# Norm and router of 14 token tiles inside the last attention stage, and the gates' search over two experts

### What does this kernel compute?

```python
x = x + _L0_xattn_ref(_layernorm(x), ctx_1024, Wq, Wk, Wv, Wo)       # 16 heads of 64, context of 1601 rows
x = x + _L0_ffn_ref(_layernorm(x), gate_weight, W1, b1, W2, b2, Ws1, bs1, Ws2, bs2)
x = x + _L1_xattn_ref(_layernorm(x), ctx_1024, ...)
x = x + _L1_ffn_ref(_layernorm(x), ...)

def _layernorm(x, eps=1e-05):
    m = mean(x); v = var(x)
    return (x - m) / sqrt(v + eps)

def _L0_ffn_ref(x, ...):                     # 2048 tokens, 8 experts, F = 512
    scores = softmax(xf @ gate_weight.T).T                    # 8 x 2048
    vals, idx = top_k(scores.reshape(-1), 4096)               # over all experts and tokens together
    gate = zeros(8, 2048).at[idx // 2048, idx % 2048].add(vals)
    h = gelu(einsum('sd,edf->esf', xf, W1) + b1)
    y = einsum('esf,efd->esd', h, W2) + b2
    out = einsum('es,esd->sd', gate, y)
    return out + gelu(xf @ Ws1 + bs1) @ Ws2 + bs2
```

### Which lines change?

Of the expert layer's preparation, the norm of 14 of 16 tiles, their transposes and their router logits go into the last stage of the first attention, as items: statistics by one pass (bn_stats, bn_aggr) on VectorE, the root, the scaling and the copies on ScalarE, transposes and 42 matmuls on TensorE. The shared expert's weights are loaded and split there, too, on GpSimd. The last two tiles are done at the start of the expert layer, between the first up-products (after steps 1 and 2). The search's constants are set at the kernel's start. A round of the search comes every third half step from half step 10 on, so the search reaches over the steps of two experts, and expert 1's results are kept without gates and multiplied by them during expert 2. GpSimd makes the low parts for 24 steps (before: 16), VectorE the rest. The loads of the weights of experts 1 and 2 are issued before the gates. Four experts are unrolled (before: two).

The diff, cut to its core:

```diff
+            slots[10].append((STAGES, "mw", 0))
+            for n in range(7):
+                slots[26 + 2 * n].append((STAGES, "stat", n))
+            for n in range(2):
+                slots[39 + n].append((STAGES, "aggr", n))
+            slots[46].append((STAGES, "rstd", 0))
+            for t in range(14):
+                slots[50 + t if t < 8 else 58 + t].append((STAGES, "scale", t))
+            for g, slot in enumerate((58, 62, 74, 78)):
+                slots[slot].append((STAGES, "mT", g))
+            for g, slot in enumerate((66, 69, 81, 85)):
+                slots[slot].append((STAGES, "ml", g))
...
+        m_raw = c_nat[:, 8:12, :].rearrange("p c d -> p (c d)")
+        def m_tiles(g):
+            return range(4 * g, min(4 * g + 4, READY))
+        def m_xn(t):
+            return c_nat[:, t % 8, :]
...
+                for rows, w in moe_small:
+                    sp.dma_start(m_small[rows, :], w).then_inc(m_small_loaded, 16)
+                sp.wait_ge(hi_done, 13 * (B - 1) + 4)
+                sp.wait_ge(col_done, 2 * B)
+                sp.dma_start(m_raw, ws1).then_inc(m_w_loaded, 16)
+                sp.wait_ge(m_w_split, 2)
+                sp.dma_start(m_raw.rearrange("p (k d) -> p k d", d=D), ws2.rearrange("(k p) d -> p k d", p=P))\
+                  .then_inc(m_w_loaded, 16)
...
+            def split_expert(W, n):
+                pool.wait_ge(m_w_loaded, 16 * (n + 1))
+                nc.gpsimd.tensor_copy(W[0][:, :], m_raw).then_inc(m_w_split, 1)
+                pool.wait_ge(m_w_split, 2 * n + 1)
+                nc.gpsimd.tensor_tensor(W[1][:, :], m_raw, f32(W[0][:, :]), ALU.subtract).then_inc(m_w_split, 1)
...
+                    if c == STAGES - 1 and j in (9, 16):
+                        split_expert(M.W1 if j == 9 else M.W2, j != 9)
...
+                elif kind == "mw":
+                    pe.wait_ge(m_small_loaded, 16 * len(moe_small))
+                    last = nc.tensor.transpose(out[:, 0:M.ROWS], m_small[:, :], ident[0:M.ROWS, 0:M.ROWS])
+                elif kind == "mT":
+                    tiles = m_tiles(i)
+                    pe.wait_ge(m_scaled, tiles[-1] + 1)
+                    for t in tiles:
+                        last = nc.tensor.transpose(out[:, t % 4 * P:(t % 4 + 1) * P], m_xn(t), ident[:, :])
+                elif kind == "ml":
+                    taken(pe, None, use_of(the_plan(None, STAGES - 1), STAGES, "mT", i))
+                    taken(pe, None, use_of(the_plan(None, STAGES - 1), STAGES, "mw", 0))
+                    E = M.gwT[0].shape[1]
+                    for t in m_tiles(i):
+                        part, cols = out[:, t % 4 * E:(t % 4 + 1) * E], slice(t * P, (t + 1) * P)
+                        nc.tensor.matmul(part, M.xT[0][:, cols], M.gwT[0][:, :], start=True, stop=False)
+                        nc.tensor.matmul(part, M.xT[0][:, cols], M.gwT[1][:, :], start=False, stop=False)
+                        last = nc.tensor.matmul(part, M.xT[1][:, cols], M.gwT[0][:, :], start=False, stop=True)
...
+                if kind == "scale":
+                    if i == 0:
+                        act.wait_ge(m_factors, 1)
+                    if i >= 8 and i % 4 == 0:
+                        filled(act, None, use_of(the_plan(None, STAGES - 1), STAGES, "mT", i // 4 - 2))
+                    nc.scalar.activation(m_xn(i), XS[:, i, :], ACT.Identity, bias=m_shift[:, i:i + 1],
+                                         scale=m_stats[:, i, 1:2]).then_inc(m_scaled, 1)
...
+                elif kind == "mT":
+                    w = len(m_tiles(i)) * P
+                    nc.scalar.activation(M.xT[0][:, i * 512:i * 512 + w], X[:, bank, :w], ACT.Copy).then_inc(m_hi_done, 1)
...
+                    if c == STAGES - 1 and j == 10:
+                        act.wait_ge(m_var, 2)
+                        nc.scalar.activation(m_stats[:, :, 1], m_stats[:, :, 1], ACT.Sqrt, bias=eps[:, :]).then_inc(m_std, 1)
...
+                elif kind == "stat":
+                    if i == 0:
+                        taken(dve, None, use_of(the_plan(None, STAGES - 2), STAGES - 2, "proj", 0))
+                    for t in (2 * i, 2 * i + 1):
+                        nc.vector.bn_stats(m_parts[:, t, :], XS[:, t, :]).then_inc(m_parts_done, 1)
+                elif kind == "aggr":
+                    if i == 0:
+                        dve.wait_ge(m_parts_done, READY)
+                    for t in range(i * HALF, (i + 1) * HALF):
+                        last = nc.vector.bn_aggr(m_stats[:, t, :], m_parts[:, t, :])
+                    last.then_inc(m_var, 1)
+                elif kind == "rstd":
+                    dve.wait_ge(m_std, 1)
+                    dve.wait_ge(m_var, 2)
+                    link(nc.vector.reciprocal(m_stats[:, :, 1], m_stats[:, :, 1]))
+                    nc.vector.scalar_tensor_tensor(out=m_shift[:, :], in0=m_stats[:, :, 0], scalar=-1.0,
+                                                   in1=m_stats[:, :, 1], op0=ALU.mult, op1=ALU.mult).then_inc(m_factors, 1)
+                elif kind == "mT":
+                    w = len(m_tiles(i)) * P
+                    cols = slice(i * 512, i * 512 + w)
+                    dve.wait_ge(m_hi_done, i + 1)
+                    nc.vector.tensor_tensor(M.xT[1][:, cols], X[:, bank, :w], f32(M.xT[0][:, cols]), ALU.subtract)\
+                      .then_inc(bank_free[bank], 1)
+                elif kind == "ml":
+                    n = len(m_tiles(i))
+                    E = M.gwT[0].shape[1]
+                    filled(dve, None, use)
+                    nc.vector.tensor_copy(M.logits[:, 4 * i:4 * i + n, :],
+                                          X[:, bank, 0:n * E].rearrange("p (t e) -> p t e", e=E)).then_inc(bank_free[bank], 1)
...
+    ROUNDS = MOE_ROUNDS
+    B2 = FC * (E + 1)
+    LATE = slice(TILES - 2, TILES)
+    NORMED, LOGITS = 3, 5
+    ROUND_AT = [10 + 3 * r for r in range(ROUNDS)]
+    TIES, GATES = ROUND_AT[-1] + 3, ROUND_AT[-1] + 5
+    POOL_CUTS = STEPS + 8
+    RAW_AT = range(6, 10)
...
-            with eng.Fori(0, E // 2 - 1) as it:
-                for c in (2, 3):
+            for c in range(4):
+                body(None, c)
+            with eng.Fori(0, E // 2 - 2) as it:
+                for c in (4, 5):
                     body(it, c)
             body(None, E)
...
-            load_weights(0, ws1, ws2)
-            load_weights(1, w1[0, :, :], w2[0, :, :])
+            for c in (1, 2):
+                load_weights(c, w1[c - 1, :, :], w2[c - 1, :, :])
             sp.wait_ge(gateT_done, 1)
             sp.dma_start(gate_dram, gateT[:, :]).then_inc(gate_stored, 16)
             sp.wait_ge(gate_stored, 16)
...
                 e = at(it, 2, c)
-                load_weights(c + 1, w1[e, :, :], w2[e, :, :])
+                if it is not None or c > 1:
+                    sp.wait_ge(w_split, at(it, 8, 4 * c - 4))
+                    load_weights(c + 1, w1[e, :, :], w2[e, :, :])
                 if it is not None or c > 1:
                     sp.wait_ge(y_taken, at(it, 2 * TG, c * TG))
+                if it is None and c == 2:
+                    sp.wait_ge(raw_scaled, TG)
...
-                    for k in range(STEPS):
+                if c < 2:
+                    for k in range(max(0, min(STEPS, POOL_CUTS - c * STEPS))):
                         cut(nc.gpsimd, pool, it, c, k)
-                        if k in SPLITS:
-                            split(it, c + 1, SPLITS.index(k))
-                elif c < E:
+                if 0 < c < E:
                     for n in range(2):
                         split(it, c + 1, n)
-                for tg in range(TG):
-                    if c > 0:
+                if it is None and c == 2:
+                    for tg in range(TG):
+                        cols = acc[:, tg * 512:(tg + 1) * 512]
+                        pool.wait_ge(raw_scaled, tg + 1)
+                        nc.gpsimd.tensor_tensor(cols, cols, raw_y[:, tg, :], ALU.add).then_inc(added, 1)
+                if c >= 2:
+                    for tg in range(TG):
                         cols = acc[:, tg * 512:(tg + 1) * 512]
                         pool.wait_ge(y_taken, at(it, 2 * TG, c * TG + tg + 1))
-                        if c > 1:
-                            pool.wait_ge(added, at(it, 2 * TG, (c - 2) * TG + tg + 1))
+                        pool.wait_ge(added, at(it, 2 * TG, (c - 2) * TG + tg + 1))
                         nc.gpsimd.tensor_tensor(cols, cols, gated[:, tg % 2, :], ALU.add).then_inc(added, 1)
             for n in range(2):
-                split(None, 0, n)
+                split(None, 1, n)
             experts(pool, body)
...
+            def late_transposes():
+                pe.wait_ge(xn_ready, 2)
+                for t in range(2):
+                    last = nc.tensor.transpose(R[:, 1, t * P:(t + 1) * P], xn[:, t, :], ident[:, :])
                 last.then_inc(xT_filled, 1)
...
+            def late_logits():
+                pe.wait_ge(xT_done, 1)
```

(180 more changed lines are left out.)

80 lines of the change are left out of this document (27 added, 53 removed).

### What does the profiler show before the change?

The page is one execution under the profiler, slowest core; times in us unless marked ns, Lnnn a source line. Parts: engine busy times, 40 slices in busy tenths (PEclk is TensorE's granted clock), DMA queues, the critical chain, the costliest instruction groups (busy, mean ns, idle before and its releaser), DMA issues. The chain is left out here.

```text
span 2108.1 us, 35352 instructions
## 1 busy us (share of the span) xinstructions
PE 1979.0 (94%) x10757; PEld 1452.6 (69%) x10757; DVE 1682.4 (80%) x4041; ACT 1065.8 (51%) x1494; POOL 1187.1 (56%) x646
## 2 busy tenths in 40 slices
PE   7999999999999999999999999999967999779995
PEld 5767776777677777767777776777645788657774
DVE  6898888878788888888789888889557777757755
ACT  3444545354454545353544545454534899644442
POOL 4656575757466665756565665757664445224340
PEclk8999999999999999999999999999987999869997
DMA  3000000000000000000000000000000212112300
GB/s 96 1 1 17 1 4 17 1 2 4 18 2 4 17 1 1 3 18 1 4 1 17 1 3 1 1 1 1 1 21 0 92 60 80 37 47 63 83 27 24
DMA packets 56398, 40.76 MB, mean 19 GB/s; under 512 B 2517, under 2 KB 53661, under 8 KB 55197
## 3 DMA queue, kind: packets, MB, share of 16 engines
q1 hardware_dynamic: 56220, 38.57, 6.2%
HBM read 37.45 MB, written 1.11 MB: 18 GB/s over the span
## 5 line engine op out<-in xcount | busy, mean ns | idle before, releaser
L507 POOL TENSOR_TENSOR a_den<-a_den,a_probs 128x1024 f32<-128x1024 f32 x352 | 844.8, 2402 | 350.3 <-ACT a_probs L721 349.5
L721 ACT ACTIVATE a_probs<-a_probs,a_mask_col 128x1024 f32<-128x1024 f32 x416 | 478.7, 1151 | 581.9 <-DVE a_probs L916 581.7
L916 DVE TENSOR_TENSOR a_probs<-a_scores,a_shift 128x512 f32<-128x512 f32 x832 | 564.8, 685 | 158.7 <-PE a_scores L536 139.6
L852 DVE CUSTOM_DVE_ANT_0 a_work<-a_work,a_mask_row 128x400 f32<-128x400 f32 (+1 forms) x1024 | 571.6, 589 | 48.3 <-PE a_work L568 48.1
L619 PE MATMUL a_pv<-a_probs,a_V 128*64 128x256 f32 x3328 | 405.3, 386 | 0.9 <-ACT a_probs L721 0.9
L534 PE MATMUL a_scores<-a_Q_hi,a_cT_hi 128*128 128x512 f32 x832 | 346.2, 416 | 6.2 <-DVE a_probs L916 4.6
L535 PE MATMUL a_scores<-a_Q_lo,a_cT_hi 128*128 128x512 f32 x832 | 329.2, 396 | 0.0
L568 PE MATMUL a_work<-a_cT_hi,a_Q_hi 128*128 128x400 f32 (+1 forms) x1024 | 326.7, 368 | 1.4 <-DVE a_Q_lo L805 0.4
L536 PE MATMUL a_scores<-a_Q_hi,a_cT_lo 128*128 128x512 f32 x832 | 328.0, 394 | 0.0
L619 PEld LDWEIGHTS a_pv<-a_probs,a_V 128*64 128x64 f32 x3328 | 220.5, 136 | 149.3 <-issue 40.6
L568 PEld LDWEIGHTS a_work<-a_cT_hi,a_Q_hi 128*128 128x128 f32 x1024 | 194.1, 190 | 97.1 <-issue 44.2
(11 more groups left out here) (334 smaller groups left out, 2859.4 us busy)
## 6 DMA issues: line engine op xcount, KB each, us to landing
m_gate_rows<-gate_scratch SPq DMA_DIRECT2D x8, 1024.0 KB, 5.0
a_c_nat<-in_ctx_dram SPq DMA_DIRECT2D x8, 768.0 KB
b_c_in<-in_ctx_dram SPq DMA_DIRECT2D x8, 768.0 KB
b_c_nat<-in_ctx_dram SPq DMA_DIRECT2D x8, 768.0 KB
m_w_raw<-in_L_ffn_W_dram SPq DMA_DIRECT2D x16, 256.0 KB, 5.0
a_acc<-in_x_dram SPq DMA_DIRECT2D x8, 128.0 KB, 2.1
out_dram<-tokens SPq DMA_DIRECT2D x4, 256.0 KB, 2.3
tokens<-in_x_dram SPq DMA_DIRECT2D x1, 896.0 KB, 9.6
```

Of the source, the lines that this page charges most:

```text
L507: nc.gpsimd.tensor_tensor(half, so_far, probs[:, buffer(c, j), :], ALU.add).then_inc(den_added, 1)
L721: nc.scalar.activation(probs[:, buffer(c, j), :], probs[:, buffer(c, j), :], ACT.Exp, bias=mask_col[:, c // 2 % 2, chunk:chunk + 1]).then_ ...
L852: nc.vector.tensor_tensor_reduce(out=X[:, bank, :w], in0=X[:, bank, :w], in1=mask_row[:, off:off + w], scale=1.0, scalar=-3e38, op0=ALU.ad ...
L916: nc.vector.tensor_tensor(probs[:, buffer(c, j), pair * 2 * S:(pair + 1) * 2 * S], Sc[:, pair, :], shift[:, first:first + 2 * S], ALU.add) ...
```

### How fast was the old version?

| | us |
|---|---|
| time, median of 3 runs | 2109.61 (2105.67 to 2111.39) |
| the profiled execution's own time | 2109.89 |
| its span in the trace | 2108.1 |
| PE busy in the span | 1979.0 (94%) |
| DVE busy | 1682.4 (80%) |
| POOL busy | 1187.1 (56%) |
| ACT busy | 1065.8 (51%) |

### What was expected?

The prediction took a nearly idle TensorE at the seam and search rounds holding its steps as the costs to remove, against a saturated last attention stage: 18 + 13 - 6 = 25 us saved, so 2084 us, range 2071 to 2098.

### Did it help?

Run time stayed within half a per cent, down by 0.37%.

The changed kernel takes 2101.17 us (2098.31 to 2103.9), the kernel before 2108.93 (2105.67 to 2111.39) on the same chip: a ratio of 0.9963, with a 95% interval of 0.9952 to 0.9974. That is 7.8 us less, where 25 were forecast. The profiled execution after spans 2101.7 us.

A forecast was written before the change was run, and what follows sets the result against it.

The forecast's parts named there:

- the seam: Between first attention and expert layer: only two tiles left in the chain, first gelu 9 to 10 us after tokens, about 18 us saved.
- the price in the attention's last stage: Last attention stage: added router matmuls and transposes on TensorE, splits on GpSimd, and the square root among exponentials; 6 us lost.
- 13 us back from the search: First two experts: a round every one and a half steps nearly fits its 2.05 us; 13 of 17.6 us lost come back.
- the strongest way to a slower kernel: Additions stretch the saturated last attention stage by 25 us and late rounds hold TensorE in 32 steps, not 16: about 2118 us.

### Why was the prediction wrong, and where it was right?

**The main cause.** The change saved 7.8 us where 25 were forecast, mainly because it lost 12.7 us in four steps in the middle of expert 1, over two thirds of the 18.4 that it gained at the seam. Its search still has two rounds (VectorE counts, TensorE sums, VectorE narrows) and the ties to do when VectorE takes the low parts (what the split of a gelu's result leaves over) from GpSimd, at step 24 of the expert layer. From there VectorE's program has a low part, which waits for that step's gelu, ahead of the count that TensorE waits for, so TensorE stops (4.45 us at the first round, 3.33 at the ties) and goes on at the clock's lower level, with matmuls of 0.63 us in place of 0.40; four steps take 18.25 us in place of 5.55. With the handover put off to step 29 and nothing else changed, these steps take 8.20 us, and the kernel 2091.59 us against 2101.17. With a round in each step, so that the search ends before the handover, they take 5.59 us and the kernel 2092.89. With VectorE's order changed within a step only, the search's work of its second half ahead of its low part, they take 11.89 us: at the round that this reached TensorE waits 0.50 us, at the other, still behind the low part of the step before, 3.50.

**Right: the seam.** 18 us saved were forecast, with the first gelu 9 to 10 us behind the tokens. It came 9.5 us after their write ended (27.9 before): 18.4 us.

**Right: the price in the attention's last stage.** 6 us were forecast. From the last stage's start (the diagonal of shifts) to the tokens it was 97.67 us (1475.03 to 1572.70) and is 103.70 (1472.57 to 1576.27): 6.0 us. TensorE, whose products the 6 us were counted from, was busy 6.6 us more in it (94.5 in place of 87.9). The 2.46 us by which that stage began earlier are not put down to the change: in the other five kernels of this study, with the same attention, it began between 1472.6 and 1475.3 us. The ends of this stage, before and after:

```profile
1475.03 1.22 DVE L876 TENSOR_TENSOR a_shift_diag<-ident,a_neg_max 128x1024 fp32r<-128x1024 f32 x1
...
1572.70 0.42 DVE L899 TENSOR_TENSOR tokens<-a_acc,a_work 128x256 f32<-128x256 f32 x1 [3.57 <-PE a_work L590]
```

```profile
1472.57 1.23 DVE L981 TENSOR_TENSOR a_shift_diag<-ident,a_neg_max 128x1024 fp32r<-128x1024 f32 x1
...
1576.27 0.42 DVE L1041 TENSOR_TENSOR tokens<-a_acc,a_work 128x256 f32<-128x256 f32 x1 [3.57 <-PE a_work L682]
```

**Wrong: 13 us back from the search.** The step that failed: "With a round every one and a half steps, a round has 2.05 us; it nearly fits", with 4.6 of 17.6 us left to rounds that VectorE's other work makes late. Two things were missed. First, the steps under the search were taken as equal, though the change moves the low parts to VectorE within them; the diff has both, the 24 and the rounds up to half step 52, and each engine's program had to be followed across it. This is the 12.7 us above. Second, a round did not fit into the 2.05 us that it has: it took 2.82 on the mean (33.88 us for 12), and TensorE waited in seven of these 12, so a step took 1.9 us in place of 1.4. Even so the first 24 steps took 43.39 us in place of 53.72; the 32 together took 69.27 in place of 64.97. So the term was 4.3 us lost, not 13 won. Of the strongest way to a slower kernel that was named, one half came near to what happened (late rounds that hold TensorE in 32 steps instead of 16), the other, an attention stage longer by 25 us, did not.

**Missed: multiplying expert 1's results later.** Nothing was counted for it. Steps 32 to 63 took 47.61 us, 44.37 before: 3.2 us. The timeline of the kernel after shows the multiplies beside GpSimd's additions (the cause is only read from the trace; no run took it away):

```profile
1669.07 0.74 DVE L1516 SCALAR_TENSOR_TENSOR m_gated<-m_y,m_smallT,m_gate_rows 128x512 f32<-128x512 f32 x1
...
1671.37 1.77 DVE L1543 TENSOR_TENSOR m_raw_y<-m_raw_y,m_gate_rows 128x512 f32<-128x512 f32 x1
...
1673.07 4.07 DVE L1213 TENSOR_TENSOR m_h_lo<-m_h,m_h_hi 128x512 fp32r<-128x512 f32 x3
...
1673.23 1.66 POOL L1292 TENSOR_TENSOR m_acc<-m_acc,m_raw_y 128x512 f32<-128x512 f32 x1 [0.63 <-DVE m_raw_y L1543]
```

Of four multiplies with both inputs in SBUF, three took 1.77 to 1.79 us while GpSimd added; the like operation with one input in PSUM took 0.74. The low parts behind them came late, and TensorE waited for two of them, 0.64 and 0.65 us.

The sum of the profiled pair: -18.4 + 6.0 + 4.3 + 3.2, and -2.5 for the earlier start, is -7.4 us; the expert layer's last write ended 7.2 us earlier.

What stays open: what the spread search would take with short rounds. Making the two or-operations of the narrowing of single elements, with the low parts handed over at step 29, ended their stretches (0.21 us each time) but lengthened the chain by two operations, to 2.55 us for most rounds, and the first 32 steps stayed at 58.85 us (58.83 without this edit). Spread or not, these 32 steps cost about the same: with a round in each step, rounds are 1.94 to 2.25 us and the 32 steps 59.72.

### What carries over to other kernels?

When a feedback loop between two engines (count, sum, narrow) is spread over a pipeline, look in each engine's program order for what stands between one turn and the next: an operation that waits for the newest step of the pipeline takes away the lead that hides the loop. Let work change engines either before the loop begins or after it has ended. And price each phase by its own steps: here over two thirds of a gain of 18 us at a seam were lost 24 steps later, in a place that the mean busy share doesn't show (TensorE 94% before and after).

### What did the runs show of the hardware that was not expected?

Small VectorE operations stretched beside GpSimd to about as long as its instruction lasts: the or of 128x1 elements took 0.16 us alone and up to 1.14 beside GpSimd's subtractions of 1.29 us. The form mattered: with two tensors in SBUF it stretched, with a tensor of three elements and a scalar still (up to 1.07 us), with one element and a scalar not once in 57 (0.21 us each), nor did the counts over 128 elements with an accumulator (0.34). The Trainium skill, "SBUF — State Buffer", section "Who interferes with whom", states that a VectorE instruction with two inputs in SBUF contends with a GpSimd instruction that reads SBUF, under an exclusive lock; the or's 0.16 and 1.14 us and the 1.77 us of a multiply of two SBUF tensors (0.74 with one in PSUM) agree with it.

In the changed kernel with only the pace of the rounds edited, a round in every step took less time (1.94 to 2.25 us) than one in every one and a half (2.2 to 4.0): the two ors of a round (found bits, candidates) took 2.75 and 2.25 us in sum over the search with the former, 8.93 and 3.73 with the latter. With a round in every step the ors mostly fall into GpSimd's gaps: GpSimd's subtractions, of 1.27 us each, began at 1597.46, 1599.65 and 1601.71 us, and the ors of the found bits at 1599.32 and 1601.26. The spread rounds drift against the steps and meet them (1.14 us for the or at 1597.36, for one).
